# A mid-attention packing transfer moved from ScalarE's queue to SyncE's, with new instruction orders

### What does this kernel compute?

```python
x = L0_attn_hidden_states                        # (8, 512, 256)
x = x + attention0(layernorm(x))                 # 16 heads of 16, segments of 64
x = x + fp4_mlp(layernorm(x))                    # 256 -> 704 -> 256, SiLU gate
x = x + attention1(layernorm(x))                 # LoRA on q, k, v; ALiBi slopes
x = x + int8_mlp(x)                              # layernorm inside, 256 -> 1024 -> 256
# attention0: softmax over the current and the previous segment, times v, mixed with
#   a linear part: w = decayed sums of the full softmax's columns, normed;
#   kv = einsum('bhrs,bshd,bshe->brhde', w, k, v); out_lin = q @ kv
# attention1: p = softmax(s + alibi + mask); o = p @ v; o @ Wp.T
# both: the sums over the row (divisors) are gathered, inverted and multiplied onto p @ v
```

### What does the change do?

The packing DMA (`QV` to `QV`) leaves ScalarE's program, where it stood behind the second gather with a wait for the first gather, and goes to SyncE's, where it is issued after the wait for the inverses and before the store of the inverses. `rd` waits for it as before. The scheduler's durations for `zc`, `zo`, `wk` and `kv` are changed, and the offsets in `EARLIER` are new for all kinds of turn but the first, so each engine's instructions come in a new order. No arithmetic is added or removed. Of the table only the first lines for the middle turns (2 to 6) are shown.

```diff
@@ -111,23 +111,23 @@
...
-    2: {'P0': -15, 'P1': 24, 'V0': -33, 'V1': -29, 'begin0': -63, 'begin1': 19, 'close0': -59, 'close1': -121, 'down': -24, 'exp': -48,
-        'fc': -29, 'front0': -40, 'front1': -22, 'gate': 10, 'keys': -59, 'kv': -45, 'kw': -43, 'lin': -52, 'ln0': -132, 'ln2': -70,
-        'ln3': -15, 'ln4': -48, 'mask0': -66, 'mask1': -64, 'max0': 10, 'max1': -22, 'nw': -52, 'out0': -39, 'out1': -27, 'parts0': 46,
-        'parts1': 76, 'state': 40, 'store': -39, 'tok0': -11, 'tok1': 39, 'u': -34, 'wT': 32, 'ws': -36, 'x0': 75},
...
+    2: {'P0': 123, 'P1': -36, 'V0': -59, 'V1': -37, 'begin0': -24, 'begin1': -7, 'close0': -58, 'close1': -112, 'down': 12, 'exp': -45,
+        'fc': -43, 'front0': -59, 'front1': -37, 'gate': -51, 'keys': -30, 'kv': -63, 'kw': 110, 'lin': 109, 'ln0': -55, 'ln2': -53,
+        'ln3': -49, 'ln4': -161, 'mask0': 61, 'mask1': 75, 'max0': -3, 'max1': 28, 'nw': -131, 'out0': 10, 'out1': -50, 'parts0': 90,
+        'parts1': -31, 'state': 15, 'store': 129, 'tok0': -103, 'tok1': 22, 'u': -33, 'wT': -38, 'ws': -41, 'x0': -58},
...
@@ -296,22 +296,22 @@
             last = CLOSE_STEPS[L] - 1
             self.add("ACT", f"close{L}", ("cp", L, q), 0.62, [("PE", ("V", L, 4 * q + 3)), ("DVE", ("C", L, 0, last))][0:1 + q // 2]
                      + ([("DVE", ("C", 0, 1, 3))] if L == 1 else [("PE", ("lo", 2))]))
-            self.add("ACT", f"close{L}", ("zc", L, q), 0.35, [("ACT", ("cp", L, q))], late=3.0)
+            self.add("ACT", f"close{L}", ("zc", L, q), 0.25, [("ACT", ("cp", L, q))], late=3.0)
             if q % 2 == 0:
                 continue
             self.add("DVE", f"close{L}", ("C", L, h, 0), 0.45, [("ACT", ("zc", L, q))])
             if L == 0:
                 self.add("DVE", f"close{L}", ("C", L, h, 1), 0.15, [("DVE", ("C", L, h, 0))])
-            self.add("SP", f"close{L}", ("zo", L, h), 0.1, [("DVE", ("C", L, h, 1 - L))], late=2.4)
+            self.add("SP", f"close{L}", ("zo", L, h), 0.2, [("DVE", ("C", L, h, 1 - L))], late=4.2)
             self.add("ACT", f"close{L}", ("rd", L, h), 0.1, [("SP", ("zo", L, h))], late=4.0)
             self.add("DVE", f"close{L}", ("C", L, h, 2 - L), 0.6, [("ACT", ("rd", L, h))] + ([("PE", ("o", 0, NC - 1))] if L == 1 else []))
             if L == 0:
                 self.add("DVE", f"close{L}", ("C", L, h, 3), 0.6, [("DVE", ("C", L, h, 2)), ("ACT", ("linc", h))])
                 for m, (c, r, count) in enumerate(STATE_PIECES):
                     n = len(STATE_PIECES) * h + m
-                    self.add("POOL", "keys", ("wk", n), 0.19 + 0.12 * count, [("ACT", ("wTc", q - 1)), ("ACT", ("wTc", q))]
+                    self.add("POOL", "keys", ("wk", n), 0.25 + 0.2 * count, [("ACT", ("wTc", q - 1)), ("ACT", ("wTc", q))]
                              + ([("PE", ("kv", *divmod(n - 2, len(STATE_PIECES))))] if n >= 2 else []))
-                    self.add("PE", "kv", ("kv", h, m), 0.25, [("POOL", ("wk", n))], 1 if m == 0 else 0)
+                    self.add("PE", "kv", ("kv", h, m), 0.31, [("POOL", ("wk", n))], 1 if m == 0 else 0)
                 self.add("DVE", "state", ("ks", h), 0.3, [("PE", ("kv", h, LAST_PIECE))], frees=("kv", h))
                 self.add("SP", "state", ("kb", h), 0.6, [("DVE", ("ks", h)), ("PE", ("lin", h - 1))], late=4.0)
                 self.add("PE", "kv", ("lin", h), 1.6, [("SP", ("kb", h))], 1)
@@ -812,6 +812,7 @@
                         for half in range(2):
                             yield ("zo", L, half)
                             sp.wait_ge(*inverted[L].at(now, half + 1))
+                            sp.dma_start(QV[1:P:2, 0, :], QV[1:P:2, 1, :]).then_inc(packed[L].sem, 16)
                             sp.dma_start(z_rows[L, half].rearrange("s j (k n) -> (s j k) n", n=SEG), ZC[:, :]).then_inc(inverse_out[L].sem, 16)
 
                     def parts(L):
@@ -1368,8 +1369,6 @@
                                 act.wait_ge(*inverse_out[L].at(now, 16))
                             act.dma_start(ZC[32 * s:32 * s + 32, :], QV[1 - s:P:32, s, :]).then_inc(divisors_in[L][s].sem, 16)
                             if s == 1:
-                                act.wait_ge(*divisors_in[L][0].at(now, 16 * (half + 1)))
-                                act.dma_start(QV[1:P:2, 0, :], QV[1:P:2, 1, :]).then_inc(packed[L].sem, 16)
                                 yield ("rd", L, half)
                                 act.wait_ge(*inverse_out[L].at(now, 16 * (half + 1)))
                                 act.wait_ge(*divisors_in[L][1].at(now, 16 * (half + 1)))
```

### Where does the old version spend its time?

One profiled execution on the slowest core, in us unless ns is written; L12 is line 12 of the kernel. 1 busy time (PEld: TensorE's weight loads), 2 busy tenths in 40 slices (PEclk: granted clock), 3 DMA queues, 4 the chain that ended last, 5 costly groups with the idle time before them and its releaser, 6 DMA issues. The chain is left out here.

```text
span 1924.3 us, 31075 instructions
## 1 busy us (share of the span) xinstructions
PE 1619.9 (84%) x10576; PEld 905.0 (47%) x10576; DVE 1368.5 (71%) x3936; ACT 879.8 (46%) x2123; POOL 335.9 (17%) x643
## 2 busy tenths in 40 slices
PE   3774777988889889897989888898898978797797
PEld 1343533444455545554455544555464544455454
DVE  6875786868747796687857777587966787677544
ACT  2651174625625274344736266252744447242341
POOL 2142013300222012210132002220122103131020
PEclk9787888998989989897999989899898978899898
DMA  9308006230333312350330603323131500500500
GB/s 197 55 18 117 1 15 89 41 55 24 44 57 46 53 28 40 49 80 17 51 55 19 75 23 44 60 50 46 29 52 37 82 12 19 74 16 15 67 30 11
DMA packets 104410, 90.96 MB, mean 47 GB/s; under 512 B 30591, under 2 KB 96559, under 8 KB 104239
## 3 DMA queue, kind: packets, MB, share of 16 engines
q1 hardware_dynamic: 82366, 63.29, 24.4%
q10 hardware_dynamic: 21888, 25.70, 4.8%
HBM read 26.16 MB, written 4.72 MB: 16 GB/s over the span
## 5 line engine op out<-in xcount | busy, mean ns | idle before, releaser
L901 PE MATMUL ps<-ST 111*128 111x256 bf16 (+7 forms) x1024 | 290.0, 338 | 92.2 <-ACT E L1285 36.9
L1285 ACT ACTIVATE E<-ps,NM 128x256 f32<-128x256 f32 (+3 forms) x512 | 258.5, 514 | 95.4 <-DVE NM L1627 50.7
L1671 DVE TENSOR_REDUCE TM<-ps 128x1 f32<-128x384 f32 (+3 forms) x384 | 213.0, 594 | 102.2 <-PE ps L902 99.7
L1620 DVE TENSOR_REDUCE BM<-ps 128x8 f32<-128x512 f32 (+2 forms) x384 | 227.8, 593 | 35.9 <-PE ps L902 34.1
L1886 POOL TENSOR_SCALAR_AFFINE_SELECT E<-E 128x512 f32<-128x512 f32 x128 | 88.0, 688 | 837.1 <-ACT E L1303 835.8
L901 PEld LDWEIGHTS ps<-ST 96*128 96x128 bf16 (+1 forms) x1024 | 107.0, 106 | 256.6 <-issue 81.9
L902 PE MATMUL ps<-M,idb 128*128 128x128 bf16 x1024 | 226.0, 243 | 0.0
L1317 ACT ACTIVATE E<-ps 128x1024 f32<-128x1024 f32 (+3 forms) x256 | 167.5, 705 | 92.3 <-PE ps L1021 53.0
L1896 POOL TENSOR_SCALAR_AFFINE_SELECT E<-E 128x256 f32<-128x256 f32 x256 | 121.5, 482 | 417.0 <-ACT E L1317 414.5
L1141 PE MATMUL ps<-WgT,hTB 128*128 128x352 f32 x512 | 163.0, 472 | 10.2 <-DVE mlp L1777 4.4
L1303 ACT ACTIVATE E<-ps 128x768 f32<-128x768 f32 (+1 forms) x128 | 96.9, 757 | 104.8 <-PE ps L992 55.7
(11 more groups left out here) (171 smaller groups left out, 2687.8 us busy)
## 6 DMA issues: line engine op xcount, KB each, us to landing
ST<-PT SPq DMA_DIRECT2D x384, 128.0 KB, 6.4
QV<-z_rows ACTq DMA_DIRECT2D x64, 128.0 KB
xn_keys<-in_x ACTq DMA_DIRECT2D x8, 512.0 KB, 3.9
xA<-in_x ACTq DMA_DIRECT2D x8, 512.0 KB, 3.9
QV<-QV ACTq DMA_DIRECT2D x32, 128.0 KB, 2.1
out<-xC ACTq DMA_DIRECT2D x8, 512.0 KB, 3.1
ST<-MXT SPq DMA_DIRECT2D x192, 4.0 KB
w<-in_fc_q SPq DMA_DIRECT2D x2, 1024.0 KB
```

The source lines that it names most:

```text
L901: pe.matmul(d, ST[0:K, 0, p, c * P:(c + 1) * P], ST[0:K, 1, p, 0:w], start=True, stop=False)
L1285: ins = act.activation(E[:, i % 4, jj, 0:w], slot(now, key)[:, n * T // 2:n * T // 2 + w], ACT.Exp, bias=NM[:, i % 4, jj:jj + 1], accum_ou ...
L1620: return bm, counted(dve.tensor_reduce(bm, d.rearrange("p a (g n) -> p a g n", n=SEG), X, ALU.max))
L1671: dve.tensor_reduce(TM[:, c, positions], d, X, ALU.max, negate=True).then_inc(frees(now, key), 1)
```

### How long did it take before?

| | before |
|---|---|
| time, median (lowest to highest) of 3 | 1920.97 us (1915.89 to 1930.6) |
| profiled execution: its own time, span | 1926.67 us, 1924.3 us |
| TensorE busy, granted clock | 1619.9 us (84%), 0.904 |
| VectorE busy | 1368.5 us (71%) |
| ScalarE busy | 879.8 us (46%) |
| GpSimd busy | 335.9 us (17%) |

### What happened to the run time?

The edit cost 1.8% of the run time.

| | before | after |
|---|---|---|
| time, median (lowest to highest) of 4 | 1922.43 us (1915.89 to 1930.6) | 1956.97 us (1945.88 to 1967.88) |
| ratio, 95% interval | | 1.0177 (1.0107 to 1.0248) |
| profiled execution: time, span | 1926.67 us, 1924.3 us | 1955.25 us, 1953.2 us |
| TensorE busy, granted clock | 1619.9 us, 0.904 | 1629.1 us, 0.903 |

The change makes the kernel 1.8% slower. Matmuls (10,576) and vector instructions (3,936) are the same in number, so the time went into waiting and into the pace of the same work.

What follows compares the result with a forecast made beforehand. TensorE was taken to bound the kernel's middle, with 304 us idle over the 1924.3 us span. The move was put at 0 and the new orders at about 15 us won, giving 1906 us, 8 times in 10 between 1872 and 1942.

Steps and rivals of the forecast that it cites:

- the moved transfer is small, the pair at 0, within 4 us: Packing moved from ScalarE to SyncE: 17 us of issues saved, closing chains 16 us longer at worst; net 0, within 4 us.
- the new orders win about 15 us: New engine orders: other work fills half of TensorE's 24.3 us maxima wait (12 us), plus a few of VectorE's 43 us.
- The extra 0.5 us in each closing chain: Inverse store behind the packing on SyncE: each of 32 closing chains grows about 0.5 us, 16 us at the very worst.
- The named way to the other side: Short exponential and maxima waits grow 4 us in 7 or so full turns, clock falls from 0.92 towards 0.89: near 1948 us.

### Why was the prediction wrong?

**The main cause.** The new orders make the kernel 1.8% slower than before (1956.97 against 1922.43 us) by crowding SyncE's queue. In each of the five middle turns the placements of the second eight heads (13 transfers), the state blocks of the first half (8) and the first maxima rows of attention 1 (3) become ready within about 8 us and are issued back to back for 17 us. TensorE wants the state blocks in the middle of this and stands 8.2 to 8.7 us a turn; its wait for them is 45.2 us, where it was 2.9 us. These five turns grew by 30.1 us, the whole span by 28.9. With the new orders alone (the packing back on ScalarE) the kernel took 1.0084 times the time of before, with the same wait of 46.2 us. In the kernel before, putting the state transfers behind those placements, and nothing else, brought a wait of 51.6 us and took it from 1934.56 to 1961.23 us. With only the eight state transfers of the first half issued by ScalarE in these turns, the changed kernel's wait fell to 20.6 us and its time from 1.0177 to 1.0019 times that of before.

**The step "the moved transfer is small, the pair at 0, within 4 us" failed.** Moved alone, in the old orders, it takes the kernel from 1934.6 to 1887.7 us, 2.4% faster. The sum had priced the issue (32 times 0.53 us) and left out the wait in front of it: ScalarE stood until the first gather of the softmax divisors had landed, 26.2 us ahead of copies of the maxima and 16.2 us ahead of exponentials. The prediction named these two waits and booked them to the orders, though the diff deletes the very wait that they show. With the transfer on SyncE but the wait left on ScalarE the time was 0.9953 times before, so the wait made most of the gain.

**The step "the new orders win about 15 us" failed.** With the orders alone the kernel took 17 us more (1951.84 against 1934.56 us). Half of the step came true: TensorE's wait of 24.3 us for the copied maxima fell to 2.0 us. But it would have fallen by the move anyway (to 1.1 us with the move alone), and with the orders alone ScalarE showed no wait for the gathers either. The two parts of the change go for the same wait, so their gains do not add, while the orders' new wait for the state blocks comes on top. Against the move alone, the changed kernel's middle turns are 74 us longer (1148.2 against 1074.2 us).

**The extra 0.5 us in each closing chain** (the store of the inverses now stands behind the packing), which the prediction put at 16 us at the very worst, did not decide anything: with the move alone VectorE's waits for the spread inverses stayed as they were (44.3 against 43.0 us, and 12.6 against 12.3), and the kernel was faster.

**The named way to the other side was near in time, and not in its cause.** The prediction gave 1948 us for the case that it did not expect, from short waits that grow by 4 us in some seven turns and a clock that falls from 0.92 towards 0.89. It was 6 us in five turns, and the clock of the middle turns went from 0.92 to 0.91 only. What it had wrong is the kind of wait: not many short ones for exponentials and maxima, but one long one for a transfer. Its price could have been asked of the trace of the kernel before: SyncE's transfers cost about 0.6 us each to issue, so a place behind 13 others costs 8 to 10 us.

**A wait of TensorE costs more than itself.** In three stretches of a middle turn of the changed kernel (ahead of the wait, in it, behind it; the last three numbers are granted clock, DMA share, GB/s) the clock goes from its upper level (2.4 GHz) to well below it:

```profile
999.00:1009.00 10.00, 9.76 (x102) 6.12 (x90) 7.68 (x17) 2.69 (x4) 4.07 (x7) 1.00 0.67 97
1009.00:1017.30 8.30, 0.11 (x4) 0.00 (x0) 1.12 (x3) 0.00 (x0) 0.00 (x0) 0.75 0.85 93
1017.30:1025.00 7.70, 7.65 (x30) 6.81 (x31) 1.16 (x2) 1.85 (x4) 0.00 (x0) 0.61 0.01 2
```

The 14 matmuls right behind the wait took 3.25 us; where the wait was gone (state blocks ahead of the placements) the same 14 took 1.77 us. It also shows in the kernel before: in the 5.7 us behind its wait of 4.06 us for the maxima the granted clock was 0.53, near the lower level (1.2 GHz).

```profile
1004.30:1010.00 5.70, 5.65 (x62) 2.74 (x63) 2.79 (x5) 0.00 (x0) 3.23 (x5) 0.53 0.36 117
```

So the move alone gave back 23.7 us of idle and 20.2 us of busy time in the middle turns, and a wait is to be priced at more than its length. Shortening one is not enough for that: where ScalarE issued the state transfers the wait in this turn was still 3.8 us, the clock in the 4.9 us behind it was 0.50, the 14 matmuls took 3.25 us again, and the five middle turns gained idle time alone. The Trainium skill, in "TensorE: Matmul & The Clock Gate", section "HAM oscillation — how this bites in real kernels", tells of the same pattern: a wait for a DMA between bursts of matmuls lets the clock fall, and the next burst starts slow; the trace agrees, with the 0.61 above (and the 0.53 behind a wait for a copy that a DMA had held up).

**The order within a crowded queue was not the cause.** When only the state transfers were put ahead of the placements again, their wait vanished in the middle turns and one of 6.7 to 9.0 us for the maxima rows took its place; the two waits together stayed the same (64.1 against 63.4 us). The time was 1.0088 times before, so by the ratio a part of the loss may have gone all the same. Less work on the queue in that stretch was what helped most. The Trainium skill, in "DMA: Bandwidth & Descriptors", section "Issuing engines are not separate DMA queues", says that issuing from several engines saves only the time of issuing, and calls that time usually small beside the DMA itself. Here it is not small: the eight state transfers took 5.99 us to issue and began 8.6 us after the blocks were ready. The run with ScalarE issuing them agrees that the gain is in the issue and not in the transfer: in the turn shown the issue began as soon as the blocks were ready, but from its end to TensorE's matmul 6.7 us passed instead of 1.8, so that the wait of 8.25 us shrank by only 4.4.

**What stays open.** Whether the move still costs something within the new orders was not settled: the ratio was 1.0177 with it and 1.0084 without, with intervals that just touch, but these were not measured side by side, and the two profiled spans differ by 3.5 us only (1953.2 and 1949.7). The crowd on SyncE's queue accounts for the loss against before, and is not shown to be all that the new orders cost: with ScalarE issuing the state transfers the kernel was at 1.0019, with the move alone at 0.9761. Of the 53 us that its middle turns are longer than those of the move alone, 24 are idle and 29 busy time of TensorE. Its waits for the state blocks and for the maxima rows were still 41.3 us, against 5.4 us with the move alone; what the rest is was not taken apart.

### What carries over to other kernels?

When a diff moves a transfer to another engine, price the wait in front of it and not only the issue: look for the row "engine waits for the DMA that this wait names", since in an in-order program everything behind stands too. Before a new order is counted as a gain, look at which transfers become ready together on the one issuing queue, and how long that run is against the time at which TensorE wants its last member; here a swap within the run only handed the wait on. And two changes that go for the same wait do not add.

### What did the runs show of the hardware that was not expected?

A gather of 8 KB issued at 997.81 us had not landed until about 1003 us, by ScalarE's wait for it, just behind the last placements of the same turn (issued up to 997.9 us). The state transfers issued by ScalarE while SyncE issued placements landed 5.1 us after their issue in the median, those of the other stretches 1.9 us. A granted clock below full, 0.53 to 0.61, stood behind waits of TensorE of 4 and 8 us (0.50 behind one of 3.8 us), and nearly half of what the move alone gained (20.2 of 43.9 us in the middle turns) was the same matmuls running at a higher clock.
